# Second attention layer: a transpose one slot later, a logits unit ahead of a product, an exponential ahead of two copies

## The edit

In each step the transpose of the first half's maxima moves behind the transposed logits of unit 6 on TensorE, and the logits of unit 6 move ahead of the ternary product and the third group of weighted values. On ScalarE the exponentials of unit 5 go ahead of the copy of the ternary layer's transposed input and of the maxima rows, and these two change places. On VectorE the maxima of unit 6 are taken before the ternary layer's addition and statistics, and those of unit 7 before the scaling.

```diff
@@ ScalarE
                         copy_xT(b, 1)
+                        exponentials(b, 5)
+                        copy_yT("tern", b + 3)
                         copy_nrow(b + 1, 0)
-                        copy_yT("tern", b + 3)
-                        exponentials(b, 5)
                         exponentials(b, 6)
@@ VectorE
+                        maxima(b + 1, 6)
                         if has(b + 3):
...
                             statistics("attn", b + 3)
-                        maxima(b + 1, 6)
+                        maxima(b + 1, 7)
                         scale("attn", b + 3)
-                        maxima(b + 1, 7)
                         maxima_parts(b + 1, 1)
@@ TensorE
                         transposed_logits(b, 5)
-                        maxima_to_rows(b + 1, 0)
                         if has(b + 3):
...
                             features("tern", b + 3)
                         logits(b + 1, 5)
                         transposed_logits(b, 6)
+                        maxima_to_rows(b + 1, 0)
+                        logits(b + 1, 6)
                         if has(b + 3):
...
                             project_tokens(pe, 2, wt).then_inc(ffn_ps, 1)
                         weighted_values(b, 2)
-                        logits(b + 1, 6)
                         transposed_logits(b, 7)
                         logits(b + 1, 7)
```

## What the kernel has to compute

```python
h = h + _L0_ffn_ref(_layernorm(h), ...)    # "tern": x @ (ternary weight * scale)
h = h + _L1_attn_ref(_layernorm(h), ...)   # "attn"
...
scores = (jnp.einsum('bqhd,bkhd->bhqk', q, k) + mask) * inv_scale   # 16 heads of 16
attn = jax.nn.softmax(scores, axis=-1)
out = jnp.einsum('bhqk,bkhd->bqhd', attn, v)
...
h = h + _L1_ffn_ref(_layernorm(h), ...)    # "four": y + bias, one real weight here
```

## Where the time went without the edit

| what | value |
|---|---|
| time, median of 3 | 1972.82 us |
| the profiled execution's own time | 1967.17 us |
| its span in the profile | 1965.0 us |
| busy share of the span: TensorE, VectorE, ScalarE | 87%, 65%, 55% |
| one undisturbed step of the last stage (from 1610.84 to 1637.97 us) | 27.13 us |
| granted clock, 1724 to 1740 us, and 1740 to 1744 us | 1.00, and 0.57 |
| an eight-matmul product on the chain of waits at 1656.68 us, and at 1740.73 us | 1.80 us, and 3.31 us |

### Its profile

The page is one execution under the profiler, slowest core; times in us unless marked ns, Lnnn a source line. Parts: engine busy times, 40 slices in busy tenths (PEclk is TensorE's granted clock), DMA queues, the critical chain, the costliest instruction groups (busy, mean ns, idle before and its releaser), DMA issues. The chain is left out here.

```text
span 1965.0 us, 41371 instructions
## 1 busy us (share of the span) xinstructions
PE 1701.2 (87%) x15542; PEld 1525.0 (78%) x15542; DVE 1278.5 (65%) x3762; ACT 1071.4 (55%) x2686; POOL 510.2 (26%) x1077
## 2 busy tenths in 40 slices
PE   6777772389999999999999999999956898889886
PEld 5665562289999999999999999999954777677764
DVE  2357663366677667766776677667655677777764
ACT  1057774146665666566657665666632454445443
POOL 0059985012222222222222222222211111111110
PEclk7688886599999999999999999999977899999998
DMA  4047878133203320332033213311004244333440
GB/s 143 1 145 241 263 247 267 55 88 87 67 24 88 87 72 18 88 87 60 31 88 87 53 37 88 87 42 32 2 1 127 84 126 142 121 119 118 138 142 18
DMA packets 110261, 187.18 MB, mean 95 GB/s; under 512 B 14117, under 2 KB 88485, under 8 KB 102149
## 3 DMA queue, kind: packets, MB, share of 16 engines
q1 hardware_dynamic: 107758, 181.01, 31.3%
q10 hardware_dynamic: 2304, 3.54, 0.6%
HBM read 112.55 MB, written 84.54 MB: 100 GB/s over the span
## 5 line engine op out<-in xcount | busy, mean ns | idle before, releaser
L817 POOL TENSOR_TENSOR ya<-ey,e 128x32 f32<-128x32 f32 x768 | 256.0, 340 | 848.3 <-ACT e L857 843.1
L1058 PE MATMUL ps<-ey 128*128 128x144 f32 x3072 | 417.0, 289 | 3.0 <-DVE ey L945 2.7
L1081 PE MATMUL ps<-gu,e 128*128 128x144 f32 (+1 forms) x3072 | 408.6, 284 | 0.4 <-DVE gu L931 0.4
L857 ACT ACTIVATE e<-ps 128x288 f32<-128x288 f32 x768 | 296.3, 419 | 203.6 <-PE ps L1058 170.2
L1058 PEld LDWEIGHTS ps<-ey 128*128 128x128 f32 x3072 | 390.1, 191 | 13.4 <-DVE ey L945 13.0
L1081 PEld LDWEIGHTS ps<-gu,e 128*128 128x128 f32 x3072 | 383.5, 191 | 10.6 <-issue 9.3
L870 ACT ACTIVATE ey<-ps 128x288 f32<-128x288 f32 x640 | 248.2, 410 | 103.1 <-PE ps L1081 73.0
L931 DVE SCALAR_TENSOR_TENSOR gu<-ey,e 128x256 f32<-128x256 f32 x640 | 278.3, 435 | 0.0
L945 DVE SCALAR_TENSOR_TENSOR ey<-ey,ya 128x32 f32<-128x32 f32 x640 | 115.4, 190 | 185.6 <-ACT ey L870 168.1
L928 DVE SCALAR_TENSOR_TENSOR gu<-e,ey 128x32 f32<-128x32 f32 x768 | 157.4, 209 | 82.5 <-ACT e L857 79.4
L1365 PE MATMUL ps<-mask,identb 128*128 128x256 bf16 x512 | 144.0, 281 | 40.5 <-DVE nmax L1270 16.3
(11 more groups left out here) (169 smaller groups left out, 3026.4 us busy)
## 6 DMA issues: line engine op xcount, KB each, us to landing
k_scratch<-k SPq DMA_DIRECT2D x16, 1024.0 KB, 5.7
k2n<-k_scratch SPq DMA_DIRECT2D x16, 1024.0 KB, 13.9
lmstk<-lm_parts SPq DMA_DIRECT2D x32, 384.0 KB, 6.8
qstk<-tok_parts SPq DMA_DIRECT2D x16, 768.0 KB, 5.5
kstk<-tok_parts SPq DMA_DIRECT2D x16, 768.0 KB, 8.3
tok_parts<-partsb SPq DMA_DIRECT2D x32, 384.0 KB, 2.6
tok_parts<-tok_parts SPq DMA_DIRECT2D x32, 256.0 KB, 4.6
tok_parts<-partsb SPq DMA_DIRECT2D x32, 256.0 KB, 2.9
```

The lines of the kernel that those rows point to most:

```text
L817: pool.tensor_tensor(ya[:, a], ey[:, a, :, P:EW], e2[:, a, :, P:EW], ALU.add).then_inc(ya_done, 1)
L857: act.activation(e2[:, a], prod(a)[:, :, 0:EW], ACT.Copy).then_inc(sq_act, 1)
L1058: last = pe.matmul(prod(a)[:, i, 0:EW], ey[:, a, i, 0:P], ey[:, a, i, :], start=True, stop=True)
L1081: last = pe.matmul(prod(a)[:, i, cols], e2[:, a, i, 0:P], gu[:, a, i, cols], start=True, stop=True)
```

## A guess before measuring

The next batch's stack load, barely in time, was taken to bound each step, leaving 0.2 us a batch: 14 x 0.2 = 2.8 us off 1972.8 us. Predicted 1970 us, range 1955 to 1984 us.

## On the chip

Change in run time: +0.41%.

The changed kernel took 1977.87 us, the median of 20 executions (1966.78 to 1986.62); the kernel before took 1968.49 us in 20 executions of the same comparison. The ratio is 1.0041, 95% interval 1.0026 to 1.0056: slower by 8 to 9 us, within 1% and clear of the noise.

The account below looks back on a forecast made before the run.

Parts of the forecast that it names:

- The three waits: TensorE, second attention layer: waits for maxima parts 1.15 us, sixth exponential 0.83, seventh maxima 0.82; 2.8 us a batch.
- A new wait of about 1 us: TensorE at the moved seventh logits: VectorE reaches the sixth maxima only after the parts and bias addition; about 1 us.
- The later copy of the maxima: Maxima copy ahead of the shift store: about 0.5 us later, it just fits the half microsecond before the store.
- Nothing of the change moves the load: Key load before the next batch's first logits: issue unmoved, median landing 5.3 us, near 1663.1 us against logits at 1663.31.
- 0.2 us a step: Net gain per batch once the saving turns into a load wait: 14 x 0.2 = 2.8 us off 1972.8 us.
- The strongest way to slower: TensorE: one long pause each step lowers its clock; 14 products add 21 us, 1994 us; slower by over 1%: 0.10.

Follow-up runs that it names:

- the four kernels in the table: Kernel before, the change, the change with 12 idle matmuls, the change with the second half's load held: medians 1967.9, 1979.3, 1959.5, 1969.6 us.

## Afterwards

### Why the prediction was right and wrong

The measured outcome, about 9 us slower, comes mainly from TensorE's clock. The change takes short waits out of each step (1.15 us for the maxima parts, about half of 0.83 us for an exponential), and because a stack load ends the step anyway, they join into one pause of 0.6 to 3.3 us in front of the next batch's first logits, and behind such a pause the granted clock fell to half in 7 of 13 steps of one trace of the changed kernel and in 4 of another, against 2 of 13 before. Each fall costs 1.62 us, measured in the kernel before with 12 idle matmuls added in each step, on two steps that had a fall and their neighbours that had none. The test that shows it: with the pause partly filled by 12 idle matmuls, and nothing else altered, the clock never fell in the 13 steps of its trace and the changed kernel took 1959.5 us instead of 1979.3 (medians of 12 and 10 executions), although its key loads landed as before (those that TensorE waits for after 5.0 us, with the change alone 5.1). In the kernel before, which hardly pauses there (4.3 us in all), the same matmuls cost 11.9 us. The executions as a whole agree: the median of their mean granted clock was 0.919 before, 0.912 with the change and 0.921 with the pause filled.

The measured time lies in the forecast range and within 1%, but it moved the other way: 2.8 us off was forecast.

Point by point:

- *The three waits could save about 2 us a step, but the stack load was only just in time, so the saving would become a wait for that load.* Right. The loads held TensorE up for 26.6 us in 14 pauses, before for 4.3 us.
- *A new wait of about 1 us at the moved seventh logits.* Right: 0.91 us in nearly every step.
- *The later copy of the maxima still fits before the shift store.* Right in the step shown: it ended at 1723.46 us, the store began at 1723.67.
- *Nothing of the change moves the load.* Right for the load that counts: in the step shown it was issued 2.96 us behind the start of the shift store, before 2.94 us, and the first halves' key loads landed after a median of 5.1 us, before 5.2. The 5.3 us that the forecast took for it is the median of both halves together. What the forecast did not see is the second half's load, which follows the first by 1.78 us instead of 3.01 and lands after a median of 7.0 us instead of 5.7; no wait of TensorE hangs on it. With the second half's load held back until the first had landed, the first landed after 4.9 us and the kernel was 9.7 us faster than the change alone, of which some 2.5 us are earlier logits and the rest stays open.
- *0.2 us a step remains, 2.8 us in all.* This is where the forecast failed: it took a pause to cost what it lasts, and so counted one long pause for the load as equal to several short waits; the clock behind the pause stood in the sum at nothing. The size of the saving itself was about right. With the falls taken out at 1.62 us each (7 and 2), and the excess of late shift stores over their usual 2.25 us (6.6 and 3.2 us), the 13 steps come to 348.5 us after and 350.9 us before, an estimate: 2.4 us less. What the sum lacked were five more falls, 5 x 1.62 = 8.1 us, and 3.3 us of late stores. That these terms add up to the measured 9.1 us is so by construction, since the saving is what they leave over. In the second trace of the changed kernel, with four falls, the same reckoning gives a saving of 1.1 us, two more falls than before (3.2 us) and 0.4 us more of late stores.
- *The strongest way to slower, a falling clock in every step, +21 us.* The mechanism was the right one, mis-sized and given too little chance: four and seven falls in 13 steps of the two traces, not one in each, and the kernel before already had two.

The Trainium skill describes this pattern in "TensorE: Matmul & The Clock Gate", section "HAM oscillation — how this bites in real kernels": a wait for a DMA between groups of matmuls throttles the clock, so that the next group starts slow. The traces agree in where the clock falls, at the pauses for the load (1.24 to 3.29 us); these are shorter than the waits of the Trainium skill's example, and not every one brought a fall.

What stays open: why the shift store took 3.9 to 4.0 us instead of 2.25 in three steps of one trace of the change and in one of the other (before: one of 13), and whether the change has a part in it, since it is mostly behind late stores that the pauses were long and the clock fell; and what tells a pause that is followed by a fall from one of the same length that is not.

### What to carry to other kernels

When waits of the busiest engine are taken away and a transfer ends the step anyway, the waits do not vanish but join into one pause, and on TensorE that pause can cost more than its length. Ask before such a change where the idle time will gather, and read the granted clock behind that place; here cheap idle matmuls there were worth 19.8 us, while the same matmuls where no pause was cost 11.9 us.

Before a slower load is blamed, take apart the loads that something waits for and those that nothing waits for. Here two loads came to overlap more, and the median over both of them, in one tile, rose from 5.3 to 5.9 us; but the one that was needed first landed as soon as before (5.1 and 5.2 us), and the whole delay fell on the second, which nothing waited for.

### What the runs showed of the hardware

The length of the pause alone did not decide whether the clock fell: it fell behind pauses of 1.24 and 1.58 us and stayed up behind others of 2.36 and 2.72 us. But longer pauses brought more falls: in the 39 steps of the three traces with such pauses (the changed kernel twice, and with the second half's load held back), the clock fell at 10 of 15 pauses of 1.7 us or more and at 2 of 24 shorter ones.

Of two loads on one queue, the first landed after a median of 5.2 us with the second issued 3.0 us later in most steps, 5.1 us with 1.8 us or less, and 4.9 us with the second held back until it had landed; the second after 5.7, 7.0 and 5.3 us.

Executions of one kernel spread with the clock: over the 63 executions of the four kernels in the table, time and mean granted clock go together (correlation -0.86, 1.3 us for each 0.001 of the clock, a straight line fitted to the executions' times and clocks).
